# Merged exponentials and silus, an early output projection, an earlier input load and new places for the side work of a four-layer sequence kernel

## The edit

Four edits and a new table of places:

- `x` of the next group is asked for in the tail of the attention of sequence 0 (for groups 2 and up), no longer at the start of `front0`.
- Of the output projection of a Mamba block, chunks 0 to 2 are multiplied once gate 2 is done; chunk 3 follows gate 3. In block 1 this holds for the first of the two sequences alone.
- One exponential reads the scores of two heads (128x1024) from two PSUM banks, in place of two of 128x512.
- z is copied out of PSUM in four parts, and one silu of 128x2048 follows; every gate waits for it.
- All numbers of `PLACES` are new; three entries are shown.

```diff
     "second": {
         "attn_b": {
...
-            "act": [21.35, 21.6, 21.85, 24.35, 24.6, 26.35, 26.6, 26.85, 28.129, 28.157, 28.186, 28.214,
-                    28.243, 28.271, 28.3, 28.329, 28.357, 28.386, 28.414, 28.443, 28.471, 28.5, 28.529,
-                    28.557, 28.586, 28.614, 28.643, 28.671, 28.7, 28.729, 28.757],
+            "act": [-5.34685, -1.95265, 7.05216, 17.25835, 19.57089, 20.50695, 20.82697, 21.64623, 23.02447,
+                    23.7677, 23.7677, 24.76163, 24.76163, 24.76163, 25.02655, 25.02655, 25.86236, 25.86236,
+                    25.86236, 26.31906, 27.07502, 27.07502, 28.55814],
...
     "even": {
...
         "rest0": {
-            "pe": [0.15, 3.9, 4.633, 4.967, 5.967, 6.633, 8.586, 8.729],
-            "act": [0.433, 0.767, 5.433, 5.767, 7.3, 7.8, 8.6, 9.225, 9.475],
+            "pe": [-12.60561, 3.61289, 4.80575, 5.77707, 6.59584, 7.43271, 8.91434, 9.74332],
+            "act": [-50.27478, 1.73674, 5.81206, 5.81206, 6.69531, 7.84561, 7.84561, 8.00001, 8.00001,
+                    8.00001],
...
     "odd": {
...
         "back0": {
-            "pe": [2.767, 3.033, 3.7, 3.9, 4.1],
+            "pe": [-19.23373, -12.50788, 2.27815, 2.27815, 2.27815, 2.27815, 3.79223],
...
         def front_scalar(act, l, g, prev):
             pc = fr[l]
             after(act, prev)
-            if l == 0 and g:
+            if l == 0 and g == 1:
                 load_x(act, g)
...
             for m in range(IC):
-                tables(SILU)
                 act.wait_ge(pc.of(f"m{IC + m}"), pc.upto(g, f"m{IC + m}"))
                 wait_prior(act, "scan", l, g, f"yg{m}")
-                nc.scalar.activation(sz[:, m, :], side[pc.bank[f"m{IC + m}"]], ACT.Silu).then_inc(pc.next(f"z{m}"), 1)
+                nc.scalar.activation(sz[:, m, :], side[pc.bank[f"m{IC + m}"]], ACT.Copy).then_inc(pc.next(f"z{m}"), 1)
                 yield
+            tables(SILU)
+            act.wait_ge(pc.of("z3"), pc.upto(g, "z3"))
+            nc.scalar.activation(sz[:, :, :], sz[:, :, :], ACT.Silu).then_inc(pc.next("zz"), 1)
+            yield
...
             last = f"red{PER * (c + 1) - 1}"
+            dve.wait_ge(rs[l].of("zz"), rs[l].upto(g, "zz"))
             dve.wait_ge(pc.of(last), pc.upto(g, last))
...
+            def project_out(b, chunks):
+                key = f"y{b}" if l == 0 else f"g{b}"
+                for k in range(RB):
+                    r = RB * b + k
+                    for c in chunks:
+                        ins = nc.tensor.matmul(side[pc.bank[key]][:, k * D:(k + 1) * D],
+                                               dtx[l][:, c, r * P:(r + 1) * P], w_out[l][:, c, :],
+                                               start=(c == 0 and k == 0), stop=(c == IC - 1),
+                                               skip_group_check=True)
+                if chunks[-1] == IC - 1:
+                    ins.then_inc(pc.next(key), 1)
+
+            early = range(GB) if l == 0 else range(1)
+            pe.wait_ge(sc[l].of("yg2"), sc[l].upto(g, "yg2"))
+            for b in early:
+                project_out(b, range(IC - 1))
+                yield
             pe.wait_ge(sc[l].of("yg3"), sc[l].upto(g, "yg3"))
             for b in range(GB):
-                key = f"y{b}" if l == 0 else f"g{b}"
                 if l == 1 and b:
                     pe.wait_ge(pc.of("x0"), pc.upto(g, "x0"))
...
+                project_out(b, range(IC - 1, IC) if b in early else range(IC))
                 yield
...
         def tail_scalar(act, ln, pc, n, b):
             tables(SILU)
             act.wait_ge(pc.of("h21"), pc.upto(n, "h21"))
+            if pc is at and b == 0 and 0 < n // GB < NG - 1:
+                load_x(act, n // GB + 1)
...
-                    for hh in (1, 0):
-                        if p == 0 and hh == 0:
-                            pe.wait_ge(pc.of("qa0"), pc.upto(n, "qa0"))
-                        if p > 0:
-                            pe.wait_ge(pc.of(f"x{p - 1}{hh}"), pc.upto(n, f"x{p - 1}{hh}"))
+                    free = f"x{p - 1}" if p else "qa0"
+                    pe.wait_ge(pc.of(free), pc.upto(n, free))
...
-                    for hh in range(2):
-
-                        tables(EXP_LN)
-                        act.wait_ge(pc.of(f"t{p}{hh}"), pc.upto(n, f"t{p}{hh}"))
-                        nc.scalar.activation(pts[:, (2 * p + hh) % 4, :], side[pc.bank[f"t{p}{hh}"]], ACT.Exp)\
-                          .then_inc(pc.next(f"x{p}{hh}"), 1)
-                        yield
+                    tables(EXP_LN)
+                    act.wait_ge(pc.of(f"t{p}1"), pc.upto(n, f"t{p}1"))
+                    nc.scalar.activation(pts[:, 2 * (p % 2):2 * (p % 2) + 2, :], ps[:, 4:6, :], ACT.Exp)\
+                      .then_inc(pc.next(f"x{p}"), 1)
+                    yield
```

More of the change, by code:

```diff
@@ L201 @@
         "front0": {
[L202 to L206, removed]
+            "pe": [7.54805, 18.48922, 20.98966, 21.36219, 27.55465, 29.38665, 32.45186, 32.45186, 32.45186],
+            "act": [-36.89723, 3.37648, 12.87663, 19.02257, 23.34023, 32.08839, 32.08839, 32.08839,
+                    32.45186, 32.45186, 32.45186],
+            "dve": [2.45572, 2.45572, 31.39703, 31.39703, 31.39703, 31.39703, 31.39703, 31.39703, 31.39703],
+            "pool": [3.21931, 26.83616],
+            "sp": [-31.12682, 20.29377],
         },
         "rest0": {
[L209 to L213, removed]
+            "pe": [-26.56301, 2.3614, 4.08916, 7.0923, 9.27489, 9.32633, 11.06665, 11.2072],
+            "act": [-63.63431, 1.2521, 1.90027, 5.57201, 8.50682, 9.29274, 9.29274, 9.29274, 9.29274,
+                    9.73212],
+            "dve": [2.1273, 10.63237, 11.85002, 13.87939],
+            "pool": [4.79073, 12.32672, 14.33123, 23.23369],
+            "sp": [12.9954, 14.56904],
         },
@@ L217 @@
         "attn_a": {
[3 rows of a table removed]
[L221 to L226, removed]
@@ L227 @@
-            "pool": [1.883, 19.3, 21.217],
-            "sp": [-73.273, -64.364],
[4 rows of a table added]
+            "act": [-52.65635, -29.78782, -15.20735, 0.25549, 0.55989, 1.32545, 1.58991, 1.80628, 8.35734,
+                    8.51102, 8.51102, 8.83202, 8.83202, 9.77523, 9.77523, 9.93772, 11.00384, 11.00384,
+                    11.85291, 12.57615, 14.37902, 14.40111, 16.58154],
+            "dve": [-16.3405, -15.87216, 4.21035, 4.22359, 4.22359, 4.49233, 4.97009, 5.9958, 6.11185,
+                    6.385, 6.385, 6.6105, 7.13685, 7.20926, 7.299, 7.38339, 7.38339, 7.44374, 7.44374,
+                    7.46358, 13.67782, 13.91662, 13.91662, 13.91662, 15.53324, 15.53324],
@@ L243 @@
+            "pool": [5.36147, 27.32817, 28.04101],
+            "sp": [8.23314, 11.99175],
         },
         "back0": {
[L245 to L249, removed]
+            "pe": [-20.90385, -20.14168, -20.10795, -20.10795, -20.10795, -15.54604, -8.24351],
+            "act": [-62.33961, -39.70344, -36.98916, -32.9986],
@@ L250 @@
+            "dve": [-32.2683, -32.2683, -30.65739, -21.2601, -19.23194],
+            "pool": [-54.11242, -37.69277],
+            "sp": [-84.11852, -82.5467],
         },
         "front1": {
[L252 to L255, removed]
@@ L256 @@
-            "sp": [-37.636, -28.727],
+            "pe": [-34.91324, -34.54076, -11.38241, 4.47723, 9.57004, 9.62707, 20.22762, 28.01344, 30.76678],
+            "act": [-34.93368, -30.90614, -24.25208, -16.17201, 5.70068, 9.40872, 9.40872, 9.40872, 9.40872,
+                    12.85228, 23.53024],
+            "dve": [-33.73939, -15.69035, 1.12967, 13.27428, 23.09631, 23.09631, 23.85129, 23.85129,
+                    23.85129],
+            "pool": [-7.60766, -1.83368],
+            "sp": [-30.81335, -6.21365],
@@ L257 @@
         },
         "mid0": {
[L259 to L263, removed]
+            "pe": [-11.32735, -10.30395, -6.87007, -4.5754, -4.5754, -3.08545],
+            "act": [-149.0144, -34.2746, -20.05911, -15.10633],
+            "dve": [-5.32223, -2.13934],
+            "pool": [-27.54872, 6.90404],
@@ L264 @@
+            "sp": [-15.41232, -7.98326],
         },
         "mid1": {
[L266 to L270, removed]
+            "pe": [30.23335, 30.23335, 30.23335, 30.23335, 30.30236, 31.11178],
+            "act": [-2.36807, -2.17044, 25.50249, 31.42172],
+            "dve": [26.25375, 26.78912],
+            "pool": [21.256, 32.49],
@@ L271 @@
+            "sp": [31.67026, 32.49],
         },
         "rest0": {
[L273 to L277, removed]
+            "pe": [2.28685, 3.51333, 4.20759, 5.07875, 5.07875, 5.16483, 13.77323, 23.35667],
+            "act": [-19.87308, 3.19683, 3.19683, 4.82971, 4.82971, 4.82971, 6.39711, 8.04394, 14.10824,
+                    31.30605],
@@ L278 @@
+            "dve": [3.92973, 7.50656, 14.64949, 30.70532],
+            "pool": [7.82887, 9.82241, 19.66783, 30.79528],
+            "sp": [-38.72472, -36.30414],
         },
@@ L291 @@
-            "pool": [-50, 17.8, 20.217],
```

(170 more changed lines are left out.)

158 lines of the change are left out of this document (62 added, 96 removed), and 46 rows, old and new, of the table PLACES.

## What the kernel has to compute

```python
# both Mamba blocks (4 batches of the reference are 2 here at a time; DI=512, 16 states)
xm, z = jnp.split(h @ W_in, 2, axis=-1)
xm = silu(conv(xm) + conv_b)
dtr, Bm, Cm = jnp.split(xm @ W_xp, [64, 80], axis=-1)
dt = softplus(dtr @ W_dt + b_dt)
def step(hst, inp):                       # over the 256 positions
    dA = jnp.exp(dt_t[:, :, None] * A)
    hst = hst * dA + (dt_t * x_t)[:, :, None] * B_t[:, None, :]
    return hst, jnp.einsum('bds,bs->bd', hst, C_t)
y = (ys + xm * D_param) * silu(z)
x = x + gate * (y @ W_out)
# attention
att = softmax(einsum('bnhl,bmhl->bnmh', q, k) + mask, axis=2)
y = einsum('bnmh,bmhl->bnhl', att, v)
x = x + silu(layer_norm(y) * (1 + scale) + shift) @ out_w + out_b
# linear attention: softmax of q over each head, of k over time, q @ (k^T v), the same tail
```

## Baseline

| quantity | value |
|---|---|
| time, median of 3 runs | 5276.63 us (5259.07 to 5280.05) |
| the profiled execution's own time | 5281.17 us |
| its span | 5279.4 us |
| VectorE (DVE) busy | 4659.1 us, 88% |
| TensorE (PE) busy | 4417.9 us, 84% |
| GpSimd (POOL) busy | 4055.2 us, 77% |
| ScalarE (ACT) busy | 3297.0 us, 62% |
| ScalarE table loads (L776) | 345, 442.6 us, 1283 ns each |
| exponentials of attention (L1576) | 512, 592 ns each |
| silus of z (L1057) | 128, 597 ns each |
| mean granted TensorE clock | 0.911 of full |

### Profiler output for the unedited kernel

How to read it: one execution, slowest core, us unless ns; L and a number is a source line. 1 busy time by engine, 2 the same in 40 slices (tenths; PEclk the granted TensorE clock), 3 DMA queues, 4 the chain that set the end, 5 groups by cost and what they waited for, 6 DMA issues and landing times.

```text
span 5279.4 us, 54869 instructions
## 1 busy us (share of the span) xinstructions
PE 4417.9 (84%) x16792; PEld 2404.8 (46%) x16792; DVE 4659.1 (88%) x4552; ACT 3297.0 (62%) x5598; POOL 4055.2 (77%) x2840
## 2 busy tenths in 40 slices
PE   5788888889888888988888898888889888888765
PEld 2344445444444544444454444444444444444433
DVE  4885899999999999999989899999999999997573
ACT  3455566666666666666666666666666666665352
POOL 2864787878888787888878788887878788786472
PEclk8778899999999999999989899999999899998777
DMA  5753676776767676776767677676767767675361
GB/s 194 239 191 131 222 248 218 244 230 241 241 226 247 218 240 224 248 241 223 249 210 243 221 246 243 226 249 208 246 231 242 233 227 256 207 243 188 107 225 57
DMA packets 355050, 1164.53 MB, mean 221 GB/s; under 512 B 39347, under 2 KB 79330, under 8 KB 354758
## 3 DMA queue, kind: packets, MB, share of 16 engines
q1 hardware_dynamic: 309388, 1105.98, 62.5%
q10 hardware_dynamic: 45370, 55.04, 3.2%
HBM read 1140.78 MB, written 20.10 MB: 220 GB/s over the span
## 4 chain that ended last, share of the span: by engine, by line
DVE 45%; PE 26%; issue 15%; ACT 7%; DMA 4%; POOL 3%; ACTq 0%; DVEq 0%; POOLq 0%; SPq 0%
DVE hw L1241 24%; DVE ps L1227 11%; PE ps L1481 4%; PE ps L1128 4%; PE ps L900 3%; ACT da L1177 2%; PE ps L1343 2%; PE ps L909 2%; DMA bs<-bc_scratch 2%; PE ps L1508 2%; DVE mx L1601 2%; ACT L776 2%; POOL hw L1259 2%; DVE stats L826 1%; PE ps L1426 1%
## 5 line engine op out<-in xcount | busy, mean ns | idle before, releaser
L1259 POOL TENSOR_TENSOR hw<-hw,cs 128x1024 f32<-128x1024 f32 x1024 | 2413.8, 2357 | 524.6 <-DVE hw L1241 471.8
L1241 DVE TENSOR_TENSOR_SCAN hw<-da,ps 128x1024 f32<-128x1024 f32 x1024 | 2334.9, 2280 | 29.9 <-PE ps L1128 8.4
L1177 ACT ACTIVATE da<-dt,a_neg 128x510 f32<-128x510 f32 x2048 | 1330.7, 711 | 234.8 <-DVE hw L1241 232.6
L1266 POOL TENSOR_TENSOR hw<-hw 128x512 f32<-128x512 f32 x1024 | 1298.7, 1268 | 69.6
L1227 DVE TENSOR_TENSOR ps<-ps,bs 128x1024 f32<-128x1024 f32 x1024 | 1257.1, 1228 | 67.1 <-DMA bs<-bc_scratch 36.4
L1128 PE MATMUL ps<-hw,ident 128*128 128x512 f32 x2048 | 1144.8, 662 | 64.4 <-POOL hw L1266 63.6
L1128 PEld LDWEIGHTS ps<-hw,ident 128*128 128x128 f32 x2048 | 395.6, 209 | 472.9 <-issue 301.8
L900 PE MATMUL ps<-hT,w_in 128*128 128x512 f32 x1024 | 524.3, 643 | 91.9 <-DVE dt L1088 56.5
L1576 ACT ACTIVATE pts<-ps 128x512 f32<-128x512 f32 x512 | 278.6, 592 | 347.3 <-PE ps L1508 347.3
L776 ACT ACT_TABLE_LOAD x345 | 442.6, 1283 | 6.0
L1481 PE MATMUL ps<-k,q 32*128 32x256 f32 x2048 | 345.7, 462 | 92.7 <-DVE mx L1601 82.0
(11 more groups left out here) (180 smaller groups left out, 5292.9 us busy)
## 6 DMA issues: line engine op xcount, KB each, us to landing
bs<-bc_scratch SPq DMA_DIRECT2D x1024, 512.0 KB, 5.0
cs<-bc_scratch SPq DMA_DIRECT2D x1024, 512.0 KB, 3.8
taps<-taps_scratch SPq DMA_DIRECT2D x32, 512.0 KB, 6.6
xhat<-in_x ACTq DMA_DIRECT2D x16, 512.0 KB, 5.3
gate<-gates_scratch ACTq DMA_DIRECT2D x64, 128.0 KB, 5.7
x_b<-in_x ACTq DMA_DIRECT2D x16, 512.0 KB, 11.2
x_scratch<-x_b ACTq DMA_DIRECT2D x16, 512.0 KB, 3.5
x_c<-x_scratch ACTq DMA_DIRECT2D x16, 512.0 KB, 6.3
```

Source lines behind the costliest of these rows:

```text
L1177: ins = nc.scalar.activation(da[q % (AHEAD + 1)][:, k, :, 1:S], dt_[:, c, :].rearrange("p (b s) -> p b s", b=GB)[:, :, 1:S], ACT.Exp, scal ...
L1241: nc.vector.tensor_tensor_scan(tile[:, :, :].rearrange("p n t -> p (n t)"), da[s % (AHEAD + 1)][:, :, :, :].rearrange("p n b s -> p (n b s)"),
L1259: nc.gpsimd.tensor_tensor(tile[:, :, :], tile[:, :, :], cs[s % C_RING][:, :, :], ALU.mult)\
L1266: nc.gpsimd.tensor_tensor(tile[:, 0, :], tile[:, 0, :], tile[:, 1, :], ALU.add)\
```

## Timing with the edit

The edit cost 0.79% of the run time.

The changed kernel takes 5317.95 us (median of 4 runs, 5308.64 to 5326.0); the kernel before took 5272.4 us beside it. The ratio is 1.0079, with a 95% interval from 1.0059 to 1.01. It is slower, where faster was forecast.

A forecast was written before the change was run, and what follows sets the result against it. VectorE was taken to bound the kernel, its work unchanged, so only its 620 us of idle time could be won: 30 (edges) + 3 (end) + 72 (middle) + 3 (wider exponential) = 108 us off 5277, so 5170 us, range 5080 to 5290.

The forecast's parts named there:

- The step on ScalarE: ScalarE's lists: fewer table loads of 1283 ns against four more copies per scan, about even; 62% busy, counted as nothing.
- The rival outcome that the prediction named: Gates in 32 scans: a late merged silu loses about 3 us each, about 100 us, ending at 5370; slower had chance 0.11.
- The step on the middle's waits: Middle segments: of 128 us of VectorE waits within reach, 72 us won, 54 of them from list order alone.
- The step on x: Middle segments: the early request for x takes away nearly all of VectorE's 10.6 us wait for x.
- The steps on the edges: Both crowded edges: shorter waits for the transposed attention result win 30 us in all, the wider exponential 3 us.
- The end: End segment, no scan and one lane: new places move nothing, the early projection gives 2 or 3 us.

## Review

### Why the prediction was wrong

The forecast was 5170 us (5080 to 5290), faster; the kernel took 5318 us, where the kernel before took 5272 us.

**The main cause.** Two parts of the change each cost time, the silu of all z merged into one of 128x2048 and the new places, and together they cost more than the other three edits win. With the changed code at the places of before the kernel took 5396.5 us; with only the silu of z put back to four pieces it took 5239.7 us, 157 us less, and 38 us below the 5277.3 us of the kernel before that ran beside it. So at the old places the other three edits together (wide exponential, early projection, early request for x) are worth about 38 us. Counted from that best kernel, merging the silu costs 157 us, the new places cost 105 (5344 us), and both together cost 78 (5318 us): 5277 - 38 + 78 is the measured time within 1 us. The two don't add up: at the new places the merged silu wins 26 us. Putting back only one of the two leaves the kernel slower than before. In the changed kernel the loss sits in the 14 even segments, 151.0 us each against 146.5. They stay at 151.5 with the silu in four, so there it is the new places that hold them up. At the old places the merged silu holds them at 155.0.

**The step on ScalarE failed.** It said that the table loads saved and the copies added are about even, that ScalarE is busy for 62%, and counted nothing. ScalarE's sum did fall by 88 us, and the loads from 345 to 253. But in the kernel with the changed code at the old places it was another thing that counted: how long one stretch of its list holds up what follows. The load, silu and load are 4.5 us in one piece (1.28 + 1.91 + 1.28) ahead of the decays and of the step sizes of chunk 2. There VectorE waited 3.1 us for those step sizes at step 8 of every even segment. TensorE, waiting for VectorE, stood idle 3.26 us, and its clock fell to the lower level (0.53 of full granted over 20 us, against 1.00 in the same stretch with the silu in four). It came late with the reductions, and the scan waited 3.57 us more. The even segments took 155.0 us, against 146.5. In the one even segment whose clock came back after 3.4 us the scan didn't wait, and it took 150.5 us. At the new places this chain is gone: the first function of the step sizes follows right behind the silu, without a load between, and in the 14 even segments VectorE waits for step sizes for 0.6 us in all and TensorE has no idle stretch over 1.2 us around those steps.

The Trainium skill, "TensorE: Matmul & The Clock Gate", section "Part 1: The HAM clock gate (the "warmup" mystery)", says that the array's clock falls from 2.4 to 1.2 GHz when TensorE has been idle, and is given back only after sustained work. The trace agrees on the fall, which lies inside an idle stretch of 3.26 us, and the matmuls of the reduction take twice the time (1.91 us for two, 1.98 us for four). Of the return it shows only that the lower level lasted 20.5 us, with TensorE busy for 19.04 of 20.40 us.

The Trainium skill, "ScalarE: Activation LUTs", section "What ACT_TABLE_LOAD costs", gives about 1283 ns for a table load, and a drain of about 1380 ns beside it. The load is 1283 ns here too, but the instruction behind it starts 0.02 us after its end in the timeline, so no such drain shows between them, and the measurement decides.

**The rival outcome that the prediction named was near, at the wrong instruction.** It had the gates wait for the merged silu, issued at step 8 to 9.7. The new table has it at step 7.8 in the even segments and at 10.1 in the odd ones. The gates waited for it for 0.2 us in all: it ended 12.4 us ahead of its gate in the even segments, and 0.6 us ahead in nearly all odd ones. What it held up, at the old places, is what stands behind it in ScalarE's list.

**The step on the middle's waits failed.** It added up the waits that were there and took 72 us of them as gain: half of those whose order alone changes (54 us), and most of the waits for x and for the gathered projection. Instead the 28 middle segments got 70 us longer. The waits for scores, transposes, step sizes and the projection did fall, from 117.4 to 52.0 us. But new places move work as well, and the step put nothing down for waits that come in. In the even segments, which had only 1.9 us of waits each, waits of 26.9 us for score matmuls, 23.5 for slices of B, 13.5 for the chunk copied by ScalarE and 13.3 for the transposed attention result stand where there were 3.5 in all, and the segments went from 146.5 to 151.0 us.

**The step on x failed in its sign, yet cost nothing that shows.** Its wait was to vanish and rose from 10.6 to 51.1 us, since the statistics of x now stand right behind the attention's last addition: in one odd segment x was asked for at 2436.17 us and VectorE could begin on it at 2445.94. With the statistics one step later the wait went away, 63.8 us of waits for the convolved u came up behind it, and the kernel took 5322 us, the same.

**The steps on the edges held but for the end.** 36 us were forecast for them, 33 by waits and 3 by the wide exponential. The second segment won 24.3 us, the last but one 21.6 and the last 5.1, 51 us, of which 5.7 were lost again up to the second segment. It is the new places that win this: with the changed code at the old ones these three segments are within 2 us of before. The single wait of 30.7 us for the transposed attention result near 430 us is gone; 4.8 us of waits for it are left in that stretch. The end, without a scan, got 2.8 us longer, where 3 us were forecast as won by the early projection.

**What stays open.** How the 38 us divide among the three good edits was not run. The odd segments hold them (3.1 us each), and there the waits for x and for the gathered projection (12.0 and 9.7 us in all) are gone. Whether the three edits gain at the new places too was not run. Which of the new places costs the even segments their 4.5 to 5 us wasn't isolated either; the waits named above are where it shows.

### What to carry to other kernels

On an engine that is far from full, don't price an edit by its busy time, but by the longest piece that its in-order list now has in front of an urgent instruction: with the silu merged at the old places 122 fewer table loads came with 157 us more. Fewer and longer instructions off the bounding engine are a risk wherever a chain of waits leads back to it. A table of places is fitted to one list of instructions; change both and the four combinations have to be run, as neither part can be judged from the pair. And a wait that disappears is a gain only if the segment gets shorter: compare segment lengths, not waits.

### What was not expected of the hardware

A stall of 3 us on one engine was paid twice, the second time through TensorE's clock. Inside 3.26 us of idleness the clock fell, and it stayed at the lower level for 20.5 us, though TensorE was busy for 19.04 of 20.40 us there; a second wait of 3.57 us came with it, and was missing in the one even segment whose clock came back after 3.4 us. Summed over the even segments, TensorE spent about 331 us at the lower level with the merged silu at the old places, and 95 us with the silu in four, worked out from the clock records of the two traces.
